# Transformer decoder layer on eight cores: the two query tiles of attention taken one after the other, and the graph layers' biases put into their features

**Profile.** The page is one execution under the profiler, slowest core; times in us unless marked ns, Lnnn a source line. Parts: engine busy times, 40 slices in busy tenths (PEclk is TensorE's granted clock), DMA queues, the critical chain, the costliest instruction groups (busy, mean ns, idle before and its releaser), DMA issues.

```text
span 121.4 us, 2080 instructions; the slowest of 8 cores (119.5 to 121.4 us)
## 1 busy us (share of the span) xinstructions
PE 110.2 (91%) x764; PEld 77.3 (64%) x764; DVE 79.3 (65%) x226; ACT 62.0 (51%) x150; POOL 16.6 (14%) x31
## 2 busy tenths in 40 slices
PE   7996998989999997789999999799999999999940
PEld 2432876755665672356667547356899999999820
DVE  2209669889121889999897877738999868433231
ACT  4232184740979992898622994126267476113000
POOL 7000990000484004000000000002000000000001
PEclk9999999999999999999999999999999999999998
DMA  2996899998992399830000000000000000000001
GB/s 29 252 236 119 268 323 327 325 351 308 355 329 85 123 331 302 305 157 0 0 5 0 0 0 0 3 0 0 5 0 0 0 0 0 0 5 0 0 0 43
DMA packets 3579, 13.92 MB, mean 115 GB/s; under 512 B 305, under 2 KB 1713, under 8 KB 3442
## 3 DMA queue, kind: packets, MB, share of 16 engines
q1 hardware_dynamic: 3282, 13.27, 34.4%
q10 hardware_dynamic: 288, 0.52, 2.1%
HBM read 13.66 MB, written 0.13 MB: 114 GB/s over the span
## 4 chain that ended last, share of the span: by engine, by line
issue 32%; PE 27%; DVE 16%; ACT 12%; DMA 7%; SPq 2%; POOL 1%; POOLq 0%; DVEq 0%; ACTq 0%
DMA wqkv_sb<-in_wqkv 7%; ACT work L372 5%; PE PS L509 5%; PE PS L728 3%; PE PS L650 3%; ACT work L363 2%; DVE negm L953 2%; DVE work L1017 2%; PE PS L627 2%; PE PS L532 2%; DVE negm L952 2%; PE PS L635 1%; PE PS L568 1%; ACT qk L378 1%; PE PS L656 1%
## 5 line engine op out<-in xcount | busy, mean ns | idle before, releaser
L509 PE MATMUL PS<-const-bfloat16-1.0 128*128 128x512 bf16 (+1 forms) x90 | 26.2, 401 | 1.5 <-PEq L1305 0.8
L859 PE MATMUL PS<-w,spare 128*128 128x352 f32 x96 | 18.1, 337 | 0.0
L859 PEld LDWEIGHTS PS<-w,spare 128*128 128x128 f32 x96 | 15.7, 189 | 0.4
L509 PEld LDWEIGHTS PS<-const-bfloat16-1.0 128*128 128x128 bf16 x90 | 8.9, 104 | 11.0 <-issue 4.7
L372 ACT ACTIVATE work<-work,gmin 128x256 f32<-128x256 f32 x24 | 12.0, 512 | 3.1 <-DVE gmin L1017 3.1
L875 PE MATMUL PS<-probs,work 128*128 128x256 f32 (+1 forms) x56 | 13.3, 381 | 0.0
L311 POOL TENSOR_TENSOR rstd<-vareps,mhalf 128x1 f32<-128x1 f32 x4 | 2.3, 580 | 74.3 <-DVE vareps L996 43.0
L363 ACT ACTIVATE work<-PS,self 128x256 f32<-128x256 f32 x24 | 9.3, 484 | 3.6 <-PE PS L581 3.5
L875 PEld LDWEIGHTS PS<-probs,work 128*128 128x128 f32 (+1 forms) x56 | 10.2, 190 | 1.4 <-issue 0.3
L1199 DVE SCALAR_TENSOR_TENSOR qk<-gy,comb,PS 128x176 f32<-128x176 f32 x20 | 7.0, 393 | 6.3 <-PE PS L859 6.2
L1017 DVE CUSTOM_DVE_ANT_0 work<-work,mk 128x256 f32<-128x256 f32 x24 | 8.9, 422 | 1.6 <-ACT work L363 1.4
(11 more groups left out here) (182 smaller groups left out, 193.1 us busy)
## 6 DMA issues: line engine op xcount, KB each, us to landing
probs<-in_wdown SPq DMA_DIRECT2D x1, 3584.0 KB, 15.3
wg_sb<-in_wgate SPq DMA_DIRECT2D x2, 1760.0 KB, 17.7
wu_sb<-in_wup SPq DMA_DIRECT2D x2, 1760.0 KB, 22.0
wqkv_sb<-in_wqkv ACTq DMA_DIRECT2D x2, 256.0 KB, 4.6
gw<-in_gatw SPq DMA_DIRECT2D x1, 371.0 KB, 6.8
xT_sb<-in_xT SPq DMA_DIRECT2D x2, 128.0 KB, 4.6
wqkv_sb<-in_wqkv SPq DMA_DIRECT2D x1, 256.0 KB, 7.9
x<-in_bvo SPq DMA_DIRECT2D x1, 256.0 KB, 9.5
```

The source lines that it names most:

```text
L509: pe.matmul(PS[:, bank, 0:cols], warm[:, 0:P], warm[:, 0:cols], start=True, stop=True, skip_group_check=True)
L859: mm = pe.matmul(PS[:, bank + c % 2, 0:CH], a, b, start=(n == 0), stop=(n == len(terms) - 1))
```

**Timings so far.**

| what | value |
|---|---|
| median of 3 runs | 123.91 us (122.76 to 128.49) |
| the profiled execution's own time | 123.14 us |
| its span on the slowest core | 121.4 us |
| busy: TensorE, VectorE, ScalarE, GpSimd | 110.2, 79.3, 62.0, 16.6 us |
| granted clock of TensorE, by core | 0.99 to 1.0 |
| the chain that ended last, by engine | issue 32%, PE 27%, DVE 16%, ACT 12%, DMA 7% |

**Reference program.**

```python
x = layernorm(x + attention(x))      # 16 heads of 16, RoPE, causal, D = 256, T = 256; w_qkv, w_out with biases
x = layernorm(x + graph(ctx, adj=x)) # two layers of graph attention, 8 heads of 32; x1 is the adjacency
x = layernorm(x + ffn(x))            # 16 experts of 176, top 4 by softmax, and a shared one of 704

def gat_layer(x, adj, W, a_self, a_neigh, b):
    feat = einsum('nf,hfo->hno', x, W)
    e = (feat @ a_self)[:, :, None] + (feat @ a_neigh)[:, None, :]
    e = leaky_relu(e, 0.2) + -1e10 * (1 - adj)
    out = softmax(e) @ feat + b      # per head
    return elu(concat(out))
```

**Modification.**

- Attention goes by query tile: `scores`, row maxima, `scoresT` and numerators are made in six groups (0 and 1 for the first query tile, 2 to 5 for the second), with fewer and wider reductions and exponentials; the causal mask enters first, by one broadcast matmul for a bank. The first tile is divided, projected and normed amid the numerators of the second.
- The leaky scores of the first graph layer all stand behind the numerators on ScalarE. The first layer's units start on the first tile's mask, with the second tile's moments and norm between them.
- The fold of the second layer's weights moves from ahead of the query transposes into the first layer's units.
- The biases of both graph layers are fetched as rows in pieces of 4 bytes, in the queue ahead of the feed-forward weights, split in two parts, and added by a matmul that opens the feature group. The bias passes on VectorE fall away. Residuals are added by matmuls with the identity.
- The reciprocals spread over the first tile are copied by ScalarE, those of the second by VectorE as before.
- ScalarE makes two of the sixteen high parts ahead of the feed-forward (six before), VectorE one of the sixteen low parts (three before). The last norm takes ScalarE's square root and a reciprocal in place of GpSimd's power.
- Fewer filler matmuls stand in several places.

The core of the diff:

```diff
-WARM_START, WARM_LOAD, WARM_FOLD, WARM_ROPE, WARM_NORM, WARM_UNIT, WARM_SUMS = 14, 2, 3, 1, 8, 1, 2
-WARM_TURN, WARM_SPLIT, WARM_SPREAD, WARM_OWN, WARM_LAST_OWN, WARM_BACK, WARM_FFN = 3, 2, 6, 4, 1, 4, 12
+WARM_START, WARM_LOAD, WARM_FOLD, WARM_ROPE, WARM_NORM, WARM_UNIT, WARM_SUMS = 14, 2, 3, 1, 2, 1, 1
+WARM_TURN, WARM_SPLIT, WARM_SPREAD, WARM_OWN, WARM_LAST_OWN, WARM_BACK, WARM_FFN = 2, 2, 6, 4, 1, 2, 9
...
+            sp.wait_ge(S["row_lo"], 2)
+            for i in range(NT):
+                sp.dma_start(rows_sb[:, i * D:(i + 1) * D].rearrange("o (k p) -> o k p", p=P),
+                             gatw[:, :, G_B + i:G_B + i + 1].rearrange("p k i -> i k p"),
+                             allow_slow_non_contiguous=True).then_inc(S["bias_rows_loaded"], 16)
...
-            sp.wait_ge(S["pv_done"], NH // 4)
+            sp.wait_ge(S["pv_done"], NT * NH // 4)
...
+            def numerators(i):
+                act.wait_ge(S["st_ready"], i + 1)
+                b = numerators_bank[i]
+                if i < 2:
+                    target = p0[:, 8 * i:8 * i + 8, :].rearrange("p (a r) c -> p r a c", r=2)
+                    source = PS[:, b:b + 2, :].rearrange("p r (a c) -> p r a c", c=P)
+                else:
+                    target = p1[:, 4 * (i - 2):4 * (i - 1), :].rearrange("p (a r) c -> p r a c", r=2)
+                    source = PS[:, b:b + 2, :].rearrange("p r (a c) -> p r a c", c=T)
+                act.activation(target, source, ACT.Exp, scale=DH ** -0.5).then_inc(S["exp_done"], 1)
...
+            turned_maxima(0)
+            numerators(0)
+            numerators(1)
+            act.wait_ge(S["bias_rows_loaded"], 32)
+            act.wait_ge(S["proj_ps"], NT)
+            act.activation(row2[0:1, :], rows_sb[:], ACT.Copy).then_inc(S["bias_hi"], 1)
...
+            turned_maxima(1)
+            numerators(2)
+            numerators(3)
+            turned_maxima(2)
+            numerators(4)
+            numerators(5)
+            leaky_scores(0, first_bank[0], 0)
+            leaky_scores(1, first_bank[1], 0)
...
-            act.wait_ge(S["ffn_w0_loaded"], 16 * 2)
-            high_weights(WHOLE, 0)
+            leaky_scores(2, first_bank[2], 0)
             leaky_scores(3, first_bank[3], 0)
-            high_weights(WHOLE, 1)
-            act.wait_ge(S["oT_ps"], 1)
-            act.activation(oT[:, :, 0:P], PS[:, 4, 0:D].rearrange("p (k n) -> p k n", k=KD),
-                           ACT.Copy).then_inc(S["oT_ready0"], 1)
-            act.wait_ge(S["feat_ps"], 1)
-            features(0, 0, NT, 6)
-            for w in range(2):
-                high_weights(WHOLE + 1, w)
-            for w in range(2):
-                high_weights(WHOLE + 2, w)
             for n in range(UNITS):
+                if n == 2:
+                    act.wait_ge(S["feat_ps"], 1)
+                    features(0, 0, NT, 7)
+                if n == 3:
+                    act.wait_ge(S["fold1_ps"], 1)
+                    for f in range(KD):
+                        c0 = f * 2 * GH
+                        act.activation(fold1[:, f, :].rearrange("p (s c) -> p s c", s=2)[:, :, 0:GH],
+                                       PS[:, 6, c0:c0 + GH].unsqueeze(1).broadcast_to([P, 2, GH]), ACT.Copy)
+                        ins = act.activation(folds1[:, f, :], PS[:, 6, c0 + GH:c0 + 2 * GH], ACT.Copy)
+                    ins.then_inc(S["fold1_ready"], 1)
+                if n == 7:
+                    elu_exp(0)
+                if n == 6:
+                    spread_reciprocals_of(0)
                 exps(n)
                 if n and by_act(n - 1):
                     turned_weights(n - 1)
             if by_act(UNITS - 1):
                 turned_weights(UNITS - 1)
-            elu_exp(0)
-            act.wait_ge(S["mask_ready"], NT)
-            act.activation(x1own[:, 0, :], x1[:, 0, :], ACT.Copy, scale=half[0]).then_inc(S["own_part"], 1)
             elu_exp(1)
+            act.wait_ge(S["ffn_w0_loaded"], 16 * 2)
+            for w in range(2):
+                high_weights(WHOLE, w)
...
-                if WHOLE <= c and c + SLOTS < NCH:
-                    act.wait_ge(S["u_ready"], c + 1)
+                if c + SLOTS < NCH:
+                    if WHOLE <= c:
+                        act.wait_ge(S["u_ready"], c + 1)
                     for w in range(2):
                         high_weights(c + SLOTS, w)
+            act.activation(r_s[:, 7:8], mhalf[:], ACT.Sqrt, scale=-1.0)
+            act.wait_ge(S["var_ready"], 4)
+            act.activation(rstd[:, 3:4], meanvar[:, 3, 1:2], ACT.Sqrt, bias=epsilon[:]).then_inc(S["std_ready"], 1)
...
+            def graph_bias(layer, tiles, bank):
+                pe.wait_ge(S["bias_lo"], 1)
+                pe.matmul(PS[:, bank, 0:tiles * D].rearrange("p (t c) -> p t c", c=D), ones2[:],
+                          row2[:, layer * D:(layer + 1) * D].unsqueeze(1).broadcast_to([64, tiles, D]), start=True, stop=False,
+                          skip_group_check=True)
...
+            pe.wait_ge(S["smax_done"], 6)
+            scoresT(4)
+            pe.wait_ge(S["exp_done"], 3)
+            keep_warm(1, 4, 256)
+            scoresT(5)
+            pe.wait_ge(S["sums_copied"], 1)
+            turn_sums(0, range(4)).then_inc(S["sums_ps"], 1)
+            pe.wait_ge(S["exp_done"], 4)
+            pe.wait_ge(S["onehot_ready"], 1)
+            spread(0, first_bank[0], 0)
+            pe.wait_ge(S["masked"], 3)
+            weigh_values(1, 0)
+            turn_attended(0)
+            pe.wait_ge(S["masked"], 4)
+            weigh_values(1, 1)
+            pe.wait_ge(S["wo_loaded"], 16)
+            project(0)
+            pe.wait_ge(S["exp_done"], 6)
+            spread(1, first_bank[1], 0)
+            pe.wait_ge(S["masked"], 5)
+            weigh_values(1, 2)
+            pe.wait_ge(S["masked"], 6)
+            weigh_values(1, 3)
+            spread(2, first_bank[2], 0)
+            pe.wait_ge(S["sums_copied"], 2)
+            turn_sums(1, range(3))
+            pe.wait_ge(S["sums_copied"], 3)
+            turn_sums(1, range(3, 4)).then_inc(S["sums_ps"], 1)
+            pe.wait_ge(S["z_leaky"], 1)
+            spread(3, first_bank[3], 0)
+            keep_warm(WARM_DIVIDE, 7)
+            turn_attended(1)
+            pe.wait_ge(S["xres_ready"], 1)
+            pe.matmul(PS[:, 2, 0:D], ident, xres[:, 1, :], start=True, stop=False, skip_group_check=True)
+            project(1)
+            graph_bias(0, NT, 7)
+            for t in range(NT):
+                mm = graph_features(t, 7, [(cw[:, t * P:(t + 1) * P], cw[:, T:T + D])])
+            mm.then_inc(S["feat_ps"], 1)
...
+            def row_maxima(i):
+                dve.wait_ge(S["s_ready"], i + 1)
+                t, a0, pairs = (0, 4 * i, 4) if i < 2 else (1, 2 * i - 4, 2)
+                dve.tensor_reduce(negm[:, t, 2 * a0:2 * (a0 + pairs)].rearrange("p (a r) -> p r a", r=2),
+                                  PS[:, maxima_bank[i]:maxima_bank[i] + 2, :].rearrange("p r (a c) -> p r a c", a=pairs), AX.X,
+                                  ALU.max, negate=True).then_inc(S["smax_done"], 1)
...
+            row_maxima(0)
+            low_parts(k3, D, 2, "k3_hi", "klo_dve")
+            row_maxima(1)
+            split_maxima(0, 0, PAIRS, 2)
+            row_maxima(2)
+            row_maxima(3)
+            split_maxima(1, 0, PAIRS // 2, 4)
+            row_maxima(4)
...
+            copy_sums(0, 0, 4)
+            dve.wait_ge(S["bias_hi"], 1)
+            dve.tensor_tensor(row2[32:33, :], rows_sb[:], row2[0:1, :].bitcast(f32), ALU.subtract).then_inc(S["bias_lo"], 1)
+            divide_attended(0)
+            dve.wait_ge(S["oT_ps"], 1)
+            dve.tensor_copy(oT[:, :, 0:P], PS[:, attended_bank[0], 0:D].rearrange("p (k n) -> p k n", k=KD)
+                            ).then_inc(S["oT_ready0"], 1)
             dve.wait_ge(S["xres_ready"], 1)
-            for t in range(NT):
-                dve.wait_ge(S["y_ready"], t + 1)
-                steps.link(dve.tensor_tensor(resid[:, t, :], PS[:, 2 + t, 0:D], xres[:, t, :], ALU.add))
-                moments(t, t)
+            dve.wait_ge(S["y_ready"], 1)
+            steps.link(dve.tensor_tensor(xres[:, 0, :], PS[:, attended_bank[0], D:2 * D], xres[:, 0, :], ALU.add))
+            moments(0, xres[:, 0, :])
+            copy_sums(1, 0, 3)
+            copy_sums(1, 3, 4)
+            divide_attended(1)
...
+            def negative(i, bank):
+                if i == 0:
+                    dve.wait_ge(S["recip_ready"], 1)
+                else:
+                    dve.wait_ge(S["gsum_ps"], 2)
+                    steps.link(dve.tensor_copy(gy[:, i, :], PS[:, 6, 0:D]))
                 dve.wait_ge(S["gpv_done"], i + 1)
+                dve.scalar_tensor_tensor(gneg[:, i, :], PS[:, bank, 0:D], 0.0, gy[:, i, :], ALU.min, ALU.mult).then_inc(S["gneg_ready"], 1)
+            def value(i, bank):
                 steps.link(dve.tensor_tensor(gh[:, i, :], PS[:, bank, 0:D], gy[:, i, :], ALU.mult))
```

(153 more changed lines are left out.)

472 lines of the change are left out of this document (204 added, 268 removed).

**Estimate beforehand.** It took attention and the first graph layer as bound by a nearly serial chain between TensorE, VectorE and ScalarE, the feed-forward by TensorE; 123.9 - 8 (5 + 3) - 2 + 0.5 = 114.4, predicted 114.2 us, range 110.5 to 118.5.

**After the run.** Faster: a run takes 5.7% less time than it did.

The changed kernel takes 116.19 us (116.11 to 116.34) against 123.5 us, the median of four runs. One of these four fell in a second, slower state that any kernel on all eight cores can show (128.49 us); without it the median is 123.1 us and the gain 6.9 us, and the ratio without it is 0.943, with a 95% interval of 0.937 to 0.949. Its profiled execution has a span of 114.5 us on the slowest core, where the one before had 121.4.

What follows compares the result with a forecast made beforehand.

Steps and rivals of the forecast that it cites:

- The direction and the mechanism: Whole kernel: faster by over 2% (0.93), by overlapping tile 0's tail with tile 1's numerators and starting tile 0's graph units early.
- The numerators end some 3 us earlier: Attention scores: VectorE and ScalarE idle 7.1 and 6.5 of 16.6 us, so numerators were estimated to end some 3 us earlier.
- From the last numerators to the last ELU exponential 25 us become 20, ScalarE's own work: First graph layer: ScalarE's leaky scores 7.7, exponentials 8.2, evictions and copies about 4, 20 us in all, against 25 before.
- The second layer, its norm and the last norm lose about 2 us: Second layer and norms: bias, residual and epsilon passes fall away, about 2 us by estimate.
- A stall of 0.5 us in the feed-forward: Feed-forward: 15 low-part subtractions instead of 13 run there, closer to their matmuls; 0.5 us paid back, assumed.
- The way in which it might have been slower: Before and in the feed-forward: bias-row fetch holds up ScalarE's copy, low parts come late, 127 us; slower: 0.02.
- TensorE's busy share there is largely filler matmuls: Second half of attention's tail, 37.5 to 47.4 us: most of TensorE's busy time is filler; no gain attached.
- The term of 5 us: Last numerators to last ELU exponential: 5 us of the 8 us taken off the path, from 25 us to 20.

**Why the prediction was right, and where a term was off.**

The prediction gave 114.2 us (its sum was 114.4) with a range of 110.5 to 118.5; the kernel takes 116.2. The direction and the mechanism hold.

The main cause is overlap inside attention and into the first graph layer. With all score matmuls for the maxima put back ahead of the first transposed scores, with fillers that held the clock and one small copy moved, the kernel took 119.1 us instead of 116.0: 3.1 us. With the first tile's division, projection and norm put back behind the second tile's last weighing, the second tile's norm behind the first graph unit, and fillers that held the clock, it took 118.3 us: 2.3 us. The two were undone one at a time, not together, but their sum of 5.4 us fits the 5.7 us by which the first graph layer ends earlier in the trace.

Two more pieces of the change stand beside the overlap. The first row maximum starts 4.2 us earlier (17.55 instead of 21.71 us). With this early start kept and only the order put back, the numerators ended at 37.2 us, against 37.75 before and 34.5 after: alone the start gives little. Whether the overlap would give its 3.1 us without it was not run. And the high parts of the weights moved: before, six stood ahead of the first graph exponential and ScalarE still sat idle for 2.2 us in front of it, so they held up nothing; with the earlier mask they would, as is told below of four of them put right ahead of it.

Step by step:

- The numerators end some 3 us earlier. They end at 34.47 instead of 37.75 us, 3.3 earlier. The prediction took this from idle time on VectorE and ScalarE. What the run with all maxima first adds is the reason: before, ScalarE began its numerators only at 30.3 us, behind seven of the eight pairs' maxima; after, at 23.2 us, beside the second tile's. With all maxima put first and the clock held, it began at 27.35 and ended 2.75 us late.
- From the last numerators to the last ELU exponential 25 us become 20, ScalarE's own work. This is the term that was mis-sized: 24.7 became 22.3, so 2.4 us and not 5. Two errors of opposite sign stand in it. ScalarE's work in that stretch was 18.0 us and not 20: sixteen leaky scores were put at 0.48 us each, 7.7 us, but the row they were taken from has 9.3 us busy for 24, or 0.39 each, as one starts before the last has ended, and in the trace the sixteen took 6.1 us. And ScalarE waited 4 us: 1.5 us for the second spread of node scores, which stands behind the first tile's projection on TensorE, 0.75 for the last transposes, and 1.76 for VectorE's division ahead of the last ELU exponential. A sum of one engine's work gives the least time of a stretch; a chain that hands work to and fro at its close has to be added. ScalarE was nevertheless on the path at the start: with four more high parts of 0.68 us right ahead of the first graph exponential that exponential came 2.5 us later, and the time rose by 4.4 us, with 1.9 of them alongside a fall of the clock. VectorE arrives there at the same time: the first unit's second minimum is done at about 42.1 us, where the leaky scores end at 42.04.
- The second layer, its norm and the last norm lose about 2 us. The trace gives 1.1 us up to the first feed-forward matmul and 0.6 us in the last norm. With the biases taken back into VectorE's passes, and their fetch and matmuls gone, the kernel took 116.7 us, some 0.6 us more, over both layers together.
- A stall of 0.5 us in the feed-forward. From its first matmul to VectorE's first look at the sum it took 36.35 us instead of 35.87. The third chunk's matmuls took 2.62 us (78.75 to 81.37) instead of 2.21 (85.57 to 87.78), held up for a low part, which VectorE makes only behind the first chunk's product. TensorE's timeline of the kernel after, the two halves of that chunk:

```profile
78.75 1.39 PE L968 MATMUL PS<-w,spare 128*128 128x352 f32 x6
80.32 1.21 PE L968 MATMUL PS<-w,spare 128*128 128x352 f32 x6 [0.18 <-DVE w L1090]
```

- The way in which it might have been slower, the bias rows in 4-byte pieces ahead of the feed-forward weights. The pieces are seen: the page after shows 1 and 69 GB/s in two slices from 14.3 to 20 us, where the kernel without that fetch moves 221 and 291. But ScalarE copied the rows at 26.4 us without waiting for them, the weights landed by about 54 us and the feed-forward starts at 74, so none of it lies on the path. Of such pieces the Trainium skill, in the page "DMA: Bandwidth & Descriptors", section "Why small descriptors are slow (HBM only)", says that each transfer carries a fixed overhead whatever its size. The trace agrees that their number and not their 2 KB counts: with 516 more packets under 512 B (821 against 305 before) the queue moved next to nothing for some 5 us (14 to 19), and for some 3 us (15 to 18) when the same kernel was run again. Which part of that is overhead of a transfer it does not show.
- "TensorE's busy share there is largely filler matmuls", of the end of attention. The trace before has 3.7 us of fillers among 9.0 busy, so the larger part was work. No term of the sum hangs on it.

The terms of the prediction add up to 9.5 us, and the measured gain is 6.9 (123.1 to 116.2). The term of 5 us took 2.6 too many; the other terms were within 0.3 us of the trace each. That the forecast lay only 2.0 us off is in part luck: it set out from 123.9 us, and from 123.1 the same sum gives 113.6.

What stays open: about 1 us of the gain (6.9 us on the chip of the last runs too, 122.9 to 116.0, less 3.1, 2.3 and 0.6) was not isolated. With the fold put back ahead of the query transposes alone the kernel took 116.5 us, 0.3 to 0.5 us more; the last norm gave 0.6 us by the trace alone; one of VectorE's low parts, 0.88 us at 43.3 us ahead of the first residual before, is gone from there, and no run put it back; and since the pieces were undone one by one they need not add up.

**What to carry to other kernels.**

Two row tiles that go through a softmax, a projection and a norm need not move in step: let the second tile's maxima run beside the first one's exponentials, and feed the next stage from the first tile alone; here that gave 5.4 of 6.9 us with hardly any work taken away, in a kernel whose first maximum had also been moved 4 us ahead. To size such a gain, take the busiest engine's work as the least time and add the waits of the chain that closes the stretch, which were 4 us of 22 here; take that work from the busy total of a row, not from its mean duration times the count, where instructions overlap. Before undoing or delaying anything ahead of a matmul engine's next burst, look at what keeps its clock up: the same delay cost twice as much when it left TensorE idle.

**What the runs showed of the hardware that was not expected.**

The granted clock of TensorE fell in four of the nine runs. The changed kernel has 50 filler matmuls where there were 90, and still shows 1.00 throughout the stretches above until its last matmul; from 17 to 76 us its longest wait between matmuls is 0.54 us. With the tails together TensorE sat idle for 2.3 us, and showed 0.51 from 44 to 54 us; sixteen fillers in the same gap brought that back to 1.00 and the time from 120.8 to 118.3 us, at an unchanged start of the exponentials. With the second norm first the idle gap was 3.4 us and the clock 0.53 on average over 11 us; with high parts ahead of the units it was 1.9 us, and 0.50 for 6 us. The Trainium skill, in "TensorE: Matmul & The Clock Gate", section "Part 1: The HAM clock gate (the "warmup" mystery)", has two clock levels, 1.2 and 2.4 GHz, chosen by how busy the engine has been of late. These rows agree: stretch by stretch the clock was at one or the other, or passed from one to the other, and it fell behind gaps. It came back only after some ten us, mostly of work, in the first two of these three cases. It took no single long gap: with all maxima first and the wait for the copy left in, the longest gaps were 1.1 and 1.6 us, with TensorE 0.88 and 0.83 of 2 us busy, and the clock then stood at 0.50 for 17 us.
